# Moving the RMS-norm scale of a retention layer from the attention stage to the output projection

## The edit

`ot_batch` and the tile `ot8` are gone from the retention. GpSimd multiplies `o_win` itself by the gate, so what is spilled lacks the reciprocal root. The sums of squares are kept for all heads in `ssA` (128 tokens x 64), the roots are computed in two groups of 8 after the last chunk of each head, and LAG goes from 5 to 3. In the output projection ScalarE copies the 64 columns of roots to bf16, a DMA transposes them, 4 DMAs put them into `rT_sb` with the chunk on the partition, and 16 DMAs fill a selector `sel_sb`. For every token tile TensorE then writes, by 4 matmuls, the roots of one chunk to all partitions (`rbt`, into P2), and VectorE multiplies the 16 blocks of `ogl` by them in place. TensorE's projection waits for that.

```diff
-LAG = 5
+LAG = 3
@@ retention, gpsimd
-                WG(g, sOT.h, bo["ot"] + j + 1)
+                WG(g, sOE.h, bo["oe"] + 2 * j + 1)
...
-                    in0=ot8[:, (j % 4) * 512:(j % 4 + 1) * 512],
+                    in0=o_win[:, (j % 6) * 512:(j % 6 + 1) * 512],
@@ retention, vector
-                    if c % 4 == 3:
-                        WG(v, sOE.h, b["oe"] + 8 * w + 8)
...
-                        _quake_rsqrt(v, G.rr_sb[:, wp * 4:wp * 4 + 4],
-                                     G.qk3[:, 0:4], G.qk1, G.qk2, sem=sRr)
+                WG(v, sOE.h, b["oe"] + 2 * NCH)
+                for half in range(2):
+                    sl0 = h * NCH + half * 8
+                    v.tensor_scalar(out=G.qk3[:, 0:8], in0=G.ssA[:, sl0:sl0 + 8],
...
+                    _quake_rsqrt(v, G.rrA[:, sl0:sl0 + 8],
+                                 G.qk3[:, 0:8], G.qk1, G.qk2, sem=sRr)
@@ retention, scalar
-                    if c % 4 == 1 and c >= 5:
-                        ot_batch(w - 1)
...
+                    WG(sc, sOGv.h, b["ogv"] + c - 5)
                     sc.copy(out=o_win[:, (c % 6) * 512:(c % 6 + 1) * 512],
...
-                ot_batch(NCH // 4 - 1)
@@ output projection, sync
+                    WG(sy, G.sOT.h, o0 + 1)
+                    sy.dma_start_transpose(out=rTf[:, :], in_=rrb[:, :]).then_inc(sTg.h, 16)
...
+                    for mm in range(NCH):
+                        sy.dma_start(out=sel_sb[mm:mm + 1, mm * 128:(mm + 1) * 128],
+                                     in_=ones_sb[0:1, 0:128]).then_inc(sWO2.h, 16)
...
+                    for hh in range(H):
+                        sy.dma_start(out=rT_sb[0:16, hh * 128:(hh + 1) * 128],
+                                     in_=rTf[hh * NCH:(hh + 1) * NCH, 0:128]
+                                     ).then_inc(sWO2.h, 16)
...
                     for m in range(NCH + 2):
@@ output projection, tensor
+                    def rbt(m):
+                        WG(te, G.sOT.h, o0 + 1 + m - 1)
+                        for hh in range(H):
+                            ins = te.matmul(P2[:, ...], sel_sb[0:16, m * 128:(m + 1) * 128],
+                                            rT_sb[0:16, hh * 128:(hh + 1) * 128],
+                                            start=True, stop=True)
+                        G.sRr.inc(ins)
+                    WG(te, sWO2.h, wl0 + 16 * 20)
+                    rbt(0)
+                    rbt(1)
                     for m in range(NCH):
-                        WG(te, sOLs[m % 2].h, ol0[m % 2] + 64 * (m // 2 + 1))
+                        WG(te, G.sOT.h, o0 + 1 + m + 1)
...
+                        if m + 2 < NCH:
+                            rbt(m + 2)
@@ output projection, vector
+                @blk.vector
+                def _(v):
+                    v.memset(sel_sb[:, :], 0.0)
+                    ins = v.memset(ones_sb[:, :], 1.0)
+                    sTd.inc(ins)
+                    for m in range(NCH):
+                        WG(v, sOLs[m % 2].h, ol0[m % 2] + 64 * (m // 2 + 1))
+                        WG(v, G.sRr.h, r0 + m + 1)
+                        WG(v, sTwo.h, two0 + m - 1)
+                        for k in range(16):
+                            hh = k // 4
+                            ins = v.tensor_mul(out=ogl[:, ...], in0=ogl[:, ...],
+                                               in1=P2[:, (m % 2) * 512 + hh * 128: ...])
+                        G.sOT.inc(ins)
@@ output projection, scalar
+                    sc.copy(out=rrb[:, 64:128], in_=G.rrA[:, :])
+                    sc.copy(out=rrb[:, 0:64], in_=G.rrA[:, :]).then_inc(G.sOT.h, 1)
```

More of the change, by code:

```diff
@@ L154, in build_nc @@
     rr_sb = A("rr_sb", [128, 8], F32)
+    ssA = A("ssA", [128, 64], F32)
+    rrA = A("rrA", [128, 64], F32)
     qk1 = A("qk1", [128, 8], I32)
@@ L175, in build_nc @@
                   ck_sb=ck_sb, id_sb=id_sb, gw_sb=gw_sb, xnT=xnT, Sb=Sb,
-                  ss_sb=ss_sb, rr_sb=rr_sb, qk1=qk1, qk2=qk2, qk3=qk3,
+                  ss_sb=ss_sb, rr_sb=rr_sb, ssA=ssA, rrA=rrA,
+                  qk1=qk1, qk2=qk2, qk3=qk3,
                   lm_sb=lm_sb, lr_sb=lr_sb, lb_sb=lb_sb))
@@ L353, in _phase_attn @@
     o_win = SB("o_win", [128, 6 * 512], BF16)
-    ot8 = SB("ot8", [128, 4 * 512], BF16)
     og_sb = SB("og_sb", [128, 4 * 512], BF16)
@@ L624, in _ @@
                         mask(c + 2)
-                    if c % 4 == 3:
-                        WG(v, sOE.h, b["oe"] + 8 * w + 8)
[L627 to L633, removed]
-                        _quake_rsqrt(v, G.rr_sb[:, wp * 4:wp * 4 + 4],
-                                     G.qk3[:, 0:4], G.qk1, G.qk2, sem=sRr)
+                WG(v, sOE.h, b["oe"] + 2 * NCH)
+                for half in range(2):
+                    sl0 = h * NCH + half * 8
+                    v.tensor_scalar(out=G.qk3[:, 0:8],
+                                    in0=G.ssA[:, sl0:sl0 + 8],
+                                    scalar1=1.0 / 512.0, scalar2=EPS,
+                                    op0=ALU.mult, op1=ALU.add)
+                    v.drain()
+                    _quake_rsqrt(v, G.rrA[:, sl0:sl0 + 8],
+                                 G.qk3[:, 0:8], G.qk1, G.qk2, sem=sRr)
             @blk.scalar
@@ L644, in og_evac @@
                     sOGE.n += 1
[L646 to L657, removed]
                 for c in range(NCH):
@@ L676, in _ @@
                     sOE.n += 1
-                    WG(sc, sRr.h, b["rr"] + w - 1)
                     sc.activation(out=scr[:, 0:512],
@@ L680, in _ @@
                                   func=AF.Square,
-                                  accum_out=G.ss_sb[:, (w % 2) * 4 + (c % 4):
-                                                    (w % 2) * 4 + (c % 4) + 1]
+                                  accum_out=G.ssA[:, h * NCH + c:h * NCH + c + 1]
                                   ).then_inc(sOE.h, 1)
                     sOE.n += 1
-                ot_batch(NCH // 4 - 1)
                 for c in range(NCH - LAG - 1, NCH):
@@ L737, in _phase_wo_ffn @@
             s_st = inner1.enter_context(nc.sbuf_tensor(f"s_st{s}", [128, 2 * D], BF16))
+            rrb = inner1.enter_context(nc.sbuf_tensor(f"rrb{s}", [128, 128], BF16))
+            rTf = inner1.enter_context(nc.sbuf_tensor(f"rTf{s}", [128, 128], BF16))
+            rT_sb = inner1.enter_context(nc.sbuf_tensor(f"rT{s}", [16, H * 128], BF16))
+            sel_sb = inner1.enter_context(nc.sbuf_tensor(f"sel{s}", [16, NCH * 128], BF16))
+            ones_sb = inner1.enter_context(nc.sbuf_tensor(f"ones{s}", [1, 128], BF16))
             with nc.Block() as blk:
@@ L740, in _phase_wo_ffn @@
                 wl0, two0, we0 = sWO2.n, sTwo.n, sWoE.n
+                r0, o0, td0, tg0 = G.sRr.n, G.sOT.n, sTd.n, sTg.n
                 ol0 = [sOLs[0].n, sOLs[1].n]
@@ L773, in _ @@
                 def _(sy):
+                    WG(sy, G.sOT.h, o0 + 1)
+                    sy.dma_start_transpose(out=rTf[:, :],
+                                           in_=rrb[:, :]).then_inc(sTg.h, 16)
+                    sTg.n += 16
+                    WG(sy, sTd.h, td0 + 1)
+                    for mm in range(NCH):
+                        sy.dma_start(out=sel_sb[mm:mm + 1, mm * 128:(mm + 1) * 128],
+                                     in_=ones_sb[0:1, 0:128]).then_inc(sWO2.h, 16)
+                    sWO2.n += 16 * NCH
+                    WG(sy, sTg.h, tg0 + 16)
+                    for hh in range(H):
+                        sy.dma_start(out=rT_sb[0:16, hh * 128:(hh + 1) * 128],
+                                     in_=rTf[hh * NCH:(hh + 1) * NCH, 0:128]
+                                     ).then_inc(sWO2.h, 16)
+                    sWO2.n += 16 * H
                     for m in range(NCH + 2):
@@ L796, in _ @@
                 def _(te):
+                    def rbt(m):
+                        WG(te, G.sOT.h, o0 + 1 + m - 1)
+                        for hh in range(H):
+                            ins = te.matmul(
+                                P2[:, (m % 2) * 512 + hh * 128:
+                                   (m % 2) * 512 + (hh + 1) * 128],
+                                sel_sb[0:16, m * 128:(m + 1) * 128],
+                                rT_sb[0:16, hh * 128:(hh + 1) * 128],
[4 more added lines that the diff above has]
+                    rbt(1)
                     for m in range(NCH):
-                        WG(te, sOLs[m % 2].h, ol0[m % 2] + 64 * (m // 2 + 1))
+                        WG(te, G.sOT.h, o0 + 1 + m + 1)
                         WG(te, sWoE.h, we0 + m - 1)
@@ L811, in _ @@
                         sTwo.inc(ins)
+                        if m + 2 < NCH:
[11 more added lines that the diff above has]
+                            hh = k // 4
+                            ins = v.tensor_mul(
+                                out=ogl[:, (m % 2) * 2048 + k * 128:
+                                        (m % 2) * 2048 + (k + 1) * 128],
+                                in0=ogl[:, (m % 2) * 2048 + k * 128:
```

(7 more changed lines are left out.)

## The computation

```python
o = chunk_retention(q, k, v, gamma)        # per head: 2048 tokens x 512
o = rmsnorm(o, gn_weight)                  # o * rsqrt(mean(o*o, over the 512) + EPS) * w
g = silu(x @ Wg)
o = o.reshape(B, N, 2048) * g              # 4 heads x 512
s = o @ Wo                                 # 2048 -> 1024
x = x + s * silu(ffn(xn))
```

## Where the time went without the edit

| what | value |
|---|---|
| time, median of 2 runs | 2950.76 us (2948.26 to 2953.25) |
| the profiled execution: time, and span of its slowest core | 2970.87 us, 2969.3 us |
| spans of the 8 cores | 2937.1 to 2969.3 us |
| PE busy; ACT; DVE; POOL | 2337.7 us (79%); 847.1; 744.4; 439.4 |
| `ot` on ACT, line 651 | x128, median 713 ns |
| PE idle ahead of the key transposes (line 558), ended by ACT `ktok` | 204.9 us in 120 waits |
| PE idle ahead of line 805 (output projection) until `wo_sb` loads; until `ogl` loads | 51.2 us; 29.1 us |
| `ogl` load, issue to landing | 1.9 / 2.8 / 15.6 us (min, median, max) |
| 708.7 to 797.0 us (retention of one head): PE busy, ACT busy, granted clock | 42.44 us, 44.18 us, 0.69 |
| 806.0 to 825.0 us and 825.0 to 936.0 us (output projection): DMA share | 1.09 and 0.75 |

### Profiler output for the unedited kernel

How to read it: one execution, slowest core, us unless ns; L and a number is a source line. 1 busy time by engine, 2 the same in 40 slices (tenths; PEclk the granted TensorE clock), 3 DMA queues, 4 the chain that set the end, 5 groups by cost and what they waited for, 6 DMA issues and landing times. The chain is left out here.

```text
span 2969.3 us, 32220 instructions; the slowest of 8 cores (2937.1 to 2969.3 us)
## 1 busy us (share of the span) xinstructions
PE 2337.7 (79%) x10399; PEld 1044.7 (35%) x10608; DVE 744.4 (25%) x1649; ACT 847.1 (29%) x1656; POOL 439.4 (15%) x564
## 2 busy tenths in 40 slices
PE   1586959778369999999827778595974899999999
PEld 0232424333124444444313333242431334444444
DVE  2523243332200112111243342324330001112112
ACT  2444353444301110111134443535342011111110
POOL 2012020210400220121010211202014002201210
PEclk9796979777789999999958878796976779999999
DMA  9120020200393784575380202002006837755753
GB/s 189 47 29 29 1 47 11 42 17 4 78 181 114 71 78 93 107 72 66 123 179 1 36 22 29 29 1 47 11 13 109 162 92 70 72 100 104 74 51 120
DMA packets 295313, 202.04 MB, mean 68 GB/s; under 512 B 210544, under 2 KB 259824, under 8 KB 295024
## 3 DMA queue, kind: packets, MB, share of 16 engines
q0 software_dynamic: 234240, 96.50, 28.6%
q1 hardware_dynamic: 60912, 103.48, 11.1%
HBM read 254.45 MB, written 41.94 MB: 100 GB/s over the span
## 5 line engine op out<-in xcount | busy, mean ns | idle before, releaser
L874 PE MATMUL P<-xnT,wgu 128*128 128x512 bf16 x1504 | 354.4, 387 | 27.5 <-DMA wgu<-fuw 17.5
L930 DVE TENSOR_TENSOR hT<-sg_sc,P 128x1024 bf16<-128x1024 bf16 x96 | 117.2, 1221 | 950.9 <-PE P L885 939.3
L885 PE MATMUL P<-xnT,wgu 128*128 128x512 bf16 x1504 | 347.9, 381 | 1.8
L901 PE MATMUL P<-wd_sb,hT 128*128 128x512 bf16 x1508 | 330.7, 379 | 8.2 <-DVE hT L930 6.7
L805 PE MATMUL P<-wo_sb,ogl 128*128 128x512 bf16 x1004 | 261.7, 426 | 82.0 <-DMA wo_sb<-wo 51.2
L913 ACT ACTIVATE sg_sc<-P 128x1024 bf16<-128x1024 f32 x96 | 98.3, 1024 | 568.4 <-PE P L874 562.5
L389 POOL TENSOR_TENSOR og_sb<-ot,ggb 128x512 bf16<-128x512 bf16 x128 | 143.3, 1151 | 615.5 <-ACT ot L651 615.5
L874 PEld LDWEIGHTS P<-xnT,wgu 128*128 128x128 bf16 x1536 | 149.4, 99 | 223.3 <-issue 67.4
L616 DVE SCALAR_TENSOR_TENSOR S<-S,U_ps 128x512 bf16<-128x512 bf16 x240 | 154.3, 684 | 284.3 <-PE U_ps L587 279.0
L851 POOL DMA_DIRECT2D wgu<-fgw x92 | 80.6, 877 | 977.9 <-PE P L885 967.4
L452 PE MATMUL U_ps<-wv_sb,xnT 128*128 128x512 bf16 x1004 | 221.3, 379 | 1.2
(11 more groups left out here) (86 smaller groups left out, 2275.9 us busy)
## 6 DMA issues: line engine op xcount, KB each, us to landing
wgu<-fgw POOLq DMA_DIRECT2D x96, 256.0 KB, 4.6
wgu<-fuw POOLq DMA_DIRECT2D x96, 256.0 KB, 5.2
ln_x<-x SPq DMA_DIRECT2D x32, 512.0 KB, 9.4
og_spill<-og_st SPq DMA_DIRECT2D x128, 128.0 KB, 1.7
ogl<-og_spill SPq DMA_DIRECT2D x128, 128.0 KB, 2.8
xc_sb<-x SPq DMA_DIRECT2D x32, 512.0 KB, 4.1
out<-o_sb SPq DMA_DIRECT2D x32, 512.0 KB, 5.1
wd_sb<-fdw POOLq DMA_DIRECT2D x48, 256.0 KB, 41.9
```

What stands on the lines that cost most here:

```text
L874: ins = te.matmul(fgps[:, n * 512:(n + 1) * 512], wgu[:, par * 1024 + k * 128: par * 1024 + (k + 1) * 128], G.xnT[:, k * T + tok0 + n * 51 ...
L885: ins = te.matmul(fups[:, n * 512:(n + 1) * 512], wgu[:, 2048 + par * 1024 + k * 128: 2048 + par * 1024 + (k + 1) * 128], G.xnT[:, k * T + ...
L901: ins = te.matmul(ps[:, n * 512:(n + 1) * 512], hT[:, k * 1024 + mc * 128:k * 1024 + (mc + 1) * 128], wd_sb[:, k * D + n * 512:k * D + (n ...
L930: ins = v.tensor_mul(out=hT[:, m * 1024:(m + 1) * 1024], in0=sg_sc[:, (m % 2) * 1024:(m % 2 + 1) * 1024], in1=fups[:, :])
```

## Expected

ScalarE and TensorE waiting for each other chunk by chunk was taken to bound the retention. 2950 us less 110 (eight heads) plus 55 (output projection) gave about 2895, said as 2905 us for late transfers, range 2850 to 2965 us.

## Measured

Run time went down by 2.9%.

The kernel with the change takes 0.9712 of the time of the kernel before, 95% interval 0.9695 to 0.9729: about 2866 us against 2950 us. These times are from executions in which no four cores ran at a lower granted TensorE clock than the others (with the change, the executions that did took 2969 to 3232 us); in the profiled one the cores 0 to 3 did, so all readings from here on, of every kernel, are from core 6, whose span is 2944.0 us before and 2851.7 us after (granted clock 0.882 and 0.905).

The account below looks back on a forecast made before the run.

Parts of the forecast that it names:

- allowance for late transfers: Whole kernel: the sum of about 2895 us was raised to 2905 us, since every queued transfer may land late.
- What ScalarE does extra delays the chunk.: Retention: ScalarE and TensorE wait for each other chunk by chunk; TensorE waits 204.9 us in all for `ktok`.
- The loop of a head: Retention loop: three batches of `ot` at 2.55 us each lie inside it, about 7.5 us a head.
- The end of a head: Last `o_win` copy to last transpose: 13.7 us fall to 6 us without roots and batch, so 8 us go.
- The price of the output projection: Output projection: start, multiplies and slower loads together cost 27 us a sequence, about 55 us for two.
- The start: Before `ogl` loads: 21 more SP transfers, 12 us plus landings, partly hidden behind `wo_sb` loads, put at 8 us.
- The multiplies: Output projection: a tile's 16 multiplies at 0.28 us make 4.5 us between the load and the projection.
- The loads while weights arrive: Output projection: the `ogl` wait of 8.05 us grows by the multiplies' 4.5 us, twice: 9 us.
- The two-buffer chain of load, multiply and projection: Output projection: 2.8 us load, 4.5 us multiplying, 7.07 us matmuls slightly exceed twice 7.07: 10 us a sequence.
- The way to a slower kernel: Output projection: serial landings and exposed multiplies cost 40 + 72 us a sequence, about 3065 us; over 2% slower: chance 0.09.

## Looking back

### Why the prediction was right in its range and too small in its gain

The time came out at about 2866 us, 0.9712 of before (0.9695 to 0.9729); forecast were 2905 us in a range of 2850 to 2965 us. All readings are from core 6. There the retention gave 125 us, where 110 had been forecast, and the output projection took 34 us back, where 55 had been; the last 10 us of the forecast were an allowance for late transfers that no term stood behind.

The main cause is that ScalarE no longer multiplies four tiles in a row (a batch, 2.55 us) ahead of the key scaling `ktok`, for which TensorE waits in nearly every chunk of 128 tokens (120 of 128 on core 6), and again ahead of the last transposes of a head. With just these multiplications put back in their places, with nobody using their result, the kernel took about 2953 us, ratio 1.0020 (0.9990 to 1.0051): the entire net gain was gone, and 90 of the 125 us of the retention.

**"What ScalarE does extra delays the chunk."** This step, from which the loop's gain was worked out, holds for the place and not for the work. The same 16 multiplications of a head, one a chunk behind `ktok`, took about 2863 us, and the loops stayed at 461.0 us against 460.9. ScalarE idles 1.67 us in a chunk between `ktok` and the copy to `o_win`; 0.74 us fit in there. Ahead of `ktok` nothing fits: TensorE waits there already, and comes to the output of the next chunk only behind it, so with the batch that wait grew from 1.78 to 4.21 us. So the sum over ScalarE's busy time (128 multiplications of 0.71 us, 91 us) would have named about the right size for a wrong reason.

**The loop of a head (from the first to the last copy to `o_win`), put at 7.5 us less a little.** Measured: 58.2 us in eight heads, 7.3 each. That the two are so near is in part luck. The three batches alone cost 69.6 / 8 = 8.7 us a head when put back, and the shorter lag, with which transposes follow 3 chunks behind and not 5, takes 14.6 / 8 = 1.8 us of it again, because two more transposes and copies lie in the loop. A batch costs 2.9 us, more than the 2.55 us for which it holds ScalarE, since TensorE, after idling, runs its next matmuls at the lower clock: in the run with the four in a row, the pair of state matmuls takes 1.06 us behind the batch and 0.59 us in the chunk before it (timeline of PE, core 6):

```profile
710.62 0.59 PE L590 MATMUL U_ps<-vtb,ktok 128*128 128x512 bf16 x2
...
717.42 1.06 PE L590 MATMUL U_ps<-vtb,ktok 128*128 128x512 bf16 x2
```

The difference between the two matmuls of a pair and one alone is 0.21 us at the higher and 0.43 us at the lower of the two levels (0.59 - 0.38 and 1.06 - 0.63, the single output matmul of the same chunks). The Trainium skill, page "TensorE: Matmul & The Clock Gate", section "Wait — 56ns, not 53.3ns?", gives 215.7 and 426.7 ns from start to start for 512 columns at 2.4 and 1.2 GHz; the trace agrees.

The clock is not a cause beside the batch, though: a chunk without one takes 3.67 or 4.36 us before and 3.70 or 4.41 us after, at the one level or the other. Of the 24 chunks of a core that have a batch, all 24 run their output matmuls at the lower level before, and again with the batch put back; without it 7 do, and with one multiplication a chunk 8. Of the other 96 chunks 42 do with the change and 41 with the batch put back. The granted clock of the fourth head's retention rose from 0.69 to 0.76 (windows of core 6, before and after: start and end, length, busy time of PE, PEld, DVE, ACT and POOL, granted clock, DMA share, GB/s):

```profile
710.90:792.30 81.40, 43.38 (x206) 19.23 (x206) 30.14 (x91) 43.54 (x96) 17.90 (x16) 0.69 0.07 24
```
```profile
653.10:719.10 66.00, 40.07 (x206) 18.34 (x206) 25.72 (x60) 33.55 (x80) 18.45 (x16) 0.76 0.09 29
```

**The end of a head (from the last copy to `o_win` to the last transpose), put at 8 us gained and 6 us left.** Measured: 13.7 us became 5.3 (42.4 / 8), 8.4 gained. Of these the batch is 2.6 us (20.9 / 8, put back), and the two transposes that no longer stand there 2.6 us (21.1 / 8, with the lag back at 5). The rest, 3.2 us, fits the 2.9 us that ScalarE waited there for the roots before (timeline of ACT, core 6, kernel before); that last part is by subtraction and was not run by itself.

```profile
782.69 2.56 ACT L651 ACTIVATE ot<-o_win,rr_sb 128x512 bf16<-128x512 bf16 x4 [2.90 <-DVE rr_sb L107]
```

In the loop the roots cost little: computed again after every fourth chunk, with nobody waiting, the kernel took about 2874 us, ratio 0.9756 (0.9713 to 0.9799).

So the retention gave 125 us where 110 were forecast: about 90 from the batch, 6.5 from the shorter lag (21.1 - 14.6), and some 28 that remain, 25 of them at the ends of the heads, where the roots had been waited for.

**The price of the output projection, put at 27 us a sequence.** Measured: 33.5 us for two, 17 each; without the scale and its preparation the projection took 38 us less on core 6 and the kernel about 2818 us. The steps, by the time from the end of the retention to the first copy of a projected tile, and from there to the last of the 16 copies:

| us, first and second sequence | before | after |
|---|---|---|
| end of retention to first copy | 42.3, 41.6 | 48.0, 47.1 |
| first copy to last | 124.3, 120.6 | 132.9, 134.7 |
| between two copies, most of the later tiles | 6.91 | 7.34 |

- The start was put at 8 us and is 5.6. The 21 transfers ahead of the loads take 15.3 us to issue, where 12 were put, but the weights arrive meanwhile: before, the first tile's matmuls waited four times for `wo_sb`, and after they run in one go.
- The multiplies were put at 16 times 0.28 us, 4.5 us. A row of 16 takes 3.25 us, 0.2 us from one start to the next, though each lasts 0.277 us; a lone instruction's duration was the wrong price for a row of them.
- The loads while weights arrive were to grow by the multiplies, 9 us. The longest two intervals between copies were 16.1 and 14.2 us before and are 17.9 and 14.2 us after in the first sequence (15.5 and 12.9 us, then 19.7 and 16.5 us in the second): 2 us and 8 us, 5 on average.
- One term was missing altogether: the four matmuls that spread the roots run on TensorE itself and take 0.39 us a tile. That is nearly the whole rise of 0.43 us between two copies; 15 times 0.43 is 6.5 us a sequence. The two-buffer chain of load, multiply and projection, from which the forecast had drawn 10 us, mostly just fits: TensorE's waits for it behind the loads are 1.5 us or less (timeline of PE, core 6, after):

```profile
831.90 7.07 PE L824 MATMUL P<-wo_sb,ogl 128*128 128x512 bf16 x32 [1.27 <-DVE ogl L845]
...
846.78 7.07 PE L824 MATMUL P<-wo_sb,ogl 128*128 128x512 bf16 x32 [0.15 <-issue]
...
878.33 6.85 PE L824 MATMUL P<-wo_sb,ogl 128*128 128x512 bf16 x31 [1.44 <-DVE ogl L845]
```

**The way to a slower kernel** was that transpose, copies and first load land one after another at 15 us each (put at 40 us in all, though three times 15 is 45) and the multiplies stay exposed in every tile. The transpose landed 6.5 us after its issue and the copies after about 6 us; from the issue of the transpose to VectorE's start on the first tile it is 28.4 us (753.81 - 725.40). Exposed waits exist, but for two tiles of a sequence: VectorE idled 15.26 us for the third tile's `ogl` (timeline of DVE, core 6, after), and TensorE 9.22 us behind it; for the fifth tile TensorE waited 5.13 us (9.97 and 7.38 us in the second sequence). Before, TensorE had waited 7.25 and 5.10 us for the loads of the same two tiles.

```profile
780.32 3.25 DVE L845 TENSOR_TENSOR ogl<-ogl,P 128x128 bf16<-128x128 bf16 x16 [15.26 <-DMA ogl<-og_spill]
```

### What to carry to other kernels

Before work is taken off an engine that another waits for, look where in its order the work stands: ahead of the result that is waited for, 2.55 us cost 2.55 us and more, while 0.74 us inside the wait that follows cost nothing. Spreading a batch into such waits can be tried before the work is moved to another stage, which here cost 34 of the 125 us that the move gave; whether the scale itself could have stayed in the retention in that way, with roots for every chunk, was not tried. When work moves, price every engine that it touches (the four small matmuls were forgotten), and price short instructions in a row by a row and not by one.

### What was not expected of the hardware

Sixteen VectorE multiplies with one operand in PSUM (128x128) took 3.25 us in a row while one lasts 0.277 us, so they overlap: (3.25 - 0.277) / 15 = 0.198 us from start to start. The Trainium skill, page "VectorE: DVE Perf Modes", section "The TRN2 errata — SBUF-src ops pay a fixed extra latency per instruction", has a table that gives VectorE 120 cycles and one for each element, without acceleration, from PSUM to SBUF; an estimate from it is (120 + 128) / 0.96 GHz = 258 ns each. That is near the duration of one and above the distance of two, and the measured row of 3.25 us decides.

TensorE's lower clock level came back within one batch: after waiting 4.21 us for `ktok`, its pair of matmuls took 1.06 us instead of 0.59. In all 24 chunks of the core with a batch ahead of `ktok` the output matmuls ran at the lower level, and in 7 of them without it.
